# Product-key loop: who builds the left one-hots, who splits off the low halves, and how the constant row enters

## The diff under test

The left one-hots are now written by GpSimd, one comparison of 128 elements per chosen expert pair, from a per-partition index (`ixT`). The low half of the product is now a subtraction on VectorE instead of a subtracting matmul by a negated identity and a ScalarE copy. The constant row of the similarities is now copied into the PSUM bank by ScalarE ahead of the matmuls (`seed`), which add to it, instead of a matmul of its own; its f16 splitting in the preparation is gone. The index tables are kept once instead of twice, each turned by two half-width matmuls. The index conversion goes from VectorE to ScalarE. VectorE's drains between dependent steps become waits for its own semaphores, with other work placed between, and the order within a group is changed on all engines.

```diff
-        shift = c.sb("shift", [P, S], F16)
-        shift_rows = c.sb("shift_rows", [P, P], F16)
+        shift = c.sb("shift", [P, S])
...
-            cat = b.sb("cat", [P, NC, 2, HK], F16)
-            catT = b.sb("catT", [P, 2, NC, P // 2, RUN], F16)
+            cat = b.sb("cat", [P, NC, HK], F16)
+            ixT = b.sb("ixT", [P, 2, P // 2])
+            catT = b.sb("catT", [P, 2, NC - 1, P // 2, RUN], F16)
...
+                    def lefts(v, q):
+
+                        if q == 0:
+                            pool.wait_ge(catT_ready, v + 1)
+
+                        wait_count(pool, built, NB * (v - 1) + q + 1)
+                        for n in range(MQ):
+                            m = q * MQ + n
+                            ins = pool.tensor_scalar(left[:, m // HM, m % HM, :], iota128[:],
+                                                     ixT[:, v % 2, m:m + 1], None, ALU.is_equal)
+                        ins.then_inc(left_ready, 1)
+
+                    for t in steps:
                         for g in range(NG):
...
+                            if g % 2 == 1 and has(t + 2):
+                                lefts(t + 2, g // 2)
...
-                                                   yTp[:, t % RT, yp, h, :], start=(j == 0 and h == 0 and n == 0),
-                                                   stop=False, skip_group_check=True)
+                                                   yTp[:, t % RT, yp, h, :], start=(h == 0 and n == 0),
+                                                   stop=(h == DH - 1 and n == 2))
                         mm.then_inc(o_done, 1)
 
-                    def subtract(t, g):
-
-                        if t == 0 and g == 0:
-                            pe.wait_ge(neg_ready, 1)
-                        pe.wait_ge(high_ready, NG * t + g + 1)
-                        pe.matmul(bank(t, g), neg_ident[:], GP[:, g % RING, 0, :], start=False, stop=True,
-                                  skip_group_check=True).then_inc(rest_ready, 1)
...
+                        pe.wait_ge(left_ready, NB * v + q + 1)
+                        pe.wait_ge(right_ready, 2 * v + h + 1)
...
-                    def similarities(u, s):
+                    def similarities(u, half):
 
                         pe.wait_ge(y_in[u % RT], 16 * (u // RT + 1))
-
-                        wait_count(pe, sim_copied, 2 * u + s)
-
-                        wait_count(pe, catT_ready, u - LEAD + 3)
-                        cols = slice(s * 512, (s + 1) * 512)
+                        pe.wait_ge(seed_ready, 2 * u + half + 1)
+                        cols = slice(half * 512, (half + 1) * 512)
                         for h in range(DH):
                             for n, (wp, yp) in enumerate(PASSES):
-                                pe.matmul(psS[:], yTp[:, u % RT, yp, h, :], wcp[:, wp, h, cols],
-                                          start=(h == 0 and n == 0), stop=False)
-                        pe.matmul(psS[:], shift_rows[:], shift[:, cols], start=False, stop=True).then_inc(sims_done, 1)
-
-                    def turn(u):
-
-                        pe.wait_ge(cat_ready, u + 1)
-                        wait_count(pe, catT_ready, u)
-
-                        wait_count(pe, sim_copied, 2 * min(u - 2 + LEAD, NT))
+                                mm = pe.matmul(psS[:], yTp[:, u % RT, yp, h, :], wcp[:, wp, h, cols],
+                                               start=False, stop=(h == DH - 1 and n == 2), skip_group_check=True)
+                        mm.then_inc(sims_done, 1)
+
+                    def turn(v):
+
+                        pe.wait_ge(cat_ready, v + 1)
+                        wait_count(pe, catT_ready, v)
+
+                        pe.wait_ge(sim_copied, 2 * min(v + 2, NT))
                         for n in range(NC):
-                            mm = pe.transpose(psI[:, n * P:(n + 1) * P], cat[:, n, :, :].rearrange("p s n -> p (s n)"),
-                                              ident16[:])
+                            for s in range(2):
+                                mm = pe.matmul(psS[64 * s:64 * s + 64, n * P:(n + 1) * P], cat[:, n, :], ident16[:],
+                                               start=(n == 0), stop=True, skip_group_check=True)
                         mm.then_inc(cat_turned, 1)
...
+                    pe.matmul(psS[:], ident16[:], wcp[:, 0, 0, 0:512], start=True, stop=True).then_inc(bits_set, 1)
+                    for t in steps:
                         for g in range(NG):
-                            if has(t):
-                                experts(t, g, k, i)
                             if g == 1 and has(t + 2):
                                 turn(t + 2)
                             if g % 2 == 1 and has(t + 1):
                                 build(t + 1, g // 2)
+                            if has(t):
+                                experts(t, g)
                             if g >= LAG and has(t):
-                                combine(t, g - LAG, k)
+                                combine(t, g - LAG)
                             if g < LAG and has(t - 1):
-                                combine(t - 1, NG - LAG + g, 1 - k)
+                                combine(t - 1, NG - LAG + g)
                             if g in (3, 5) and has(t + LEAD):
                                 similarities(t + LEAD, g // 5)
-                            if has(before(t, g, 1)[0]):
-                                subtract(*before(t, g, 1))
-                    run(pe, step)
-                    subtract(NT - 1, NG - 1)
                     for g in range(NG - LAG, NG):
...
-                    def low(t, g):
-
-                        act.wait_ge(rest_ready, NG * t + g + 1)
-                        act.activation(GP[:, g % RING, 1, :], bank(t, g), ACT.Copy).then_inc(parts_ready, 1)
...
+                    def copy_cat(v, s):
+
+                        rows = slice(64 * s, 64 * s + 64)
+                        src = psS[rows, :].rearrange("p (n s m) -> p n s m", n=NC, s=2)[:, :, s, :]
+                        if s == 0:
+                            act.wait_ge(cat_turned, v + 1)
+                            wait_count(act, right_ready, 2 * v - 2)
+                            wait_count(act, left_ready, NB * (v - 1))
+                        act.activation(ixT[rows, v % 2, :], src[:, 0, :], ACT.Copy)
+                        ins = act.activation(catT[rows, v % 2, :, :, :],
+                                             src[:, 1:NC, :].unsqueeze(3).broadcast_to([64, NC - 1, P // 2, RUN]), ACT.Copy)
+                        if s == 1:
+                            ins.then_inc(catT_ready, 1)
+
+                    def seed(u, half):
+
+                        if u == 0 and half == 0:
+                            act.wait_ge(bits_set, 1)
+
+                        wait_count(act, sim_copied, 2 * u + half)
+                        if half == 0:
+                            wait_count(act, catT_ready, u - 1)
+                        act.activation(psS[:], shift[:, half * 512:(half + 1) * 512], ACT.Copy).then_inc(seed_ready, 1)
+
+                    def copy_sims(u, half):
+
+                        act.wait_ge(sims_done, 2 * u + half + 1)
+                        wait_count(act, found, 2 * (u - 1) + half + 1)
+                        act.activation(sim[:, half * 512:(half + 1) * 512], psS[:], ACT.Copy).then_inc(sim_copied, 1)
...
+                    def index_values(u):
+
+                        act.wait_ge(found, 2 * u + 2)
+                        wait_count(act, chosen_ready, u)
+                        act.activation(topf[:].rearrange("p k r -> p r k"), topi[:], ACT.Copy).then_inc(topf_ready, 1)
...
+                            if has(t):
+                                high(t, g)
+                            if g == 2 and has(t + 2):
+                                copy_cat(t + 2, 1)
+                            if g == 2 and has(t + 4):
+                                seed(t + 4, 0)
+                            if g == 4 and has(t + 4):
+                                seed(t + 4, 1)
+                            if g == 4 and has(t + 3):
+                                index_values(t + 3)
...
-                        if stage == 0:
-
-                            dve.wait_ge(catT_ready, u + 1)
-                            wait_count(dve, built, NB * (u - 1) + (NB // 2) * (h + 1))
-                            dve.tensor_tensor(cells(left[:, h]), count(P), row(0, P), ALU.is_equal)
...
+                    def low(t, g):
+
+                        dve.wait_ge(high_ready, NG * t + g + 1)
+                        dve.tensor_tensor(GP[:, g % RING, 1, :], bank(t, g), GP[:, g % RING, 0, :], ALU.subtract
+                                          ).then_inc(parts_ready, 1)
...
+                    def right_hot(v, h):
+
+                        dve.wait_ge(catT_ready, v + 1)
+                        wait_count(dve, built, NB * (v - 1) + (NB // 2) * (h + 1))
```

(192 more changed lines are left out.)

219 lines of the change are left out of this document (66 added, 153 removed).

## The program it belongs to

```python
def _L0_ffn_ref(inputs, gamma, beta, w_q, keys, key_in, key_out):
    ...
    sim = jnp.einsum('pbnhd,hkpd->pbnhk', q, keys)
    s, i = jax.lax.top_k(sim, k)
    sx, sy = (s[0], s[1])
    ix, iy = (i[0], i[1])
    all_scores = (sx[..., :, None] + sy[..., None, :]).reshape(b, n, h, k * k)
    all_idx = (ix[..., :, None] * nk + iy[..., None, :]).reshape(b, n, h, k * k)
    scores, pk = jax.lax.top_k(all_scores, k)
    idx = jnp.take_along_axis(all_idx, pk, axis=-1)
    w_down = key_in[idx]
    w_up = key_out[idx]
    o = jnp.einsum('bnd,bnhkd->bnhk', inputs, w_down)
    o = jax.nn.gelu(o, approximate=False) * jax.nn.softmax(scores, axis=-1)
    return jnp.einsum('bnhk,bnhkd->bnd', o, w_up)
...
x = x + 0.5 * _L0_ffn_ref(_layernorm(x, axis=-1), ...)
x = x + _L0_attn_ref(_layernorm(x, axis=-1), ...)
x = x + 0.5 * _L0_ffn_ref(_layernorm(x, axis=-1), ...)
```

## The kernel as it stood

| | |
|---|---|
| span of the slowest core | 2651.9 us (all cores 2641.5 to 2651.9) |
| TensorE matmul busy | 2316.1 us (87%) |
| VectorE busy | 2084.4 us (79%) |
| ScalarE busy | 1579.9 us (60%) |
| GpSimd busy | 216.6 us (8%) |
| granted TensorE clock, mean | 0.930 to 0.942 of full speed |

### Its profile

The page is one execution under the profiler, slowest core; times in us unless marked ns, Lnnn a source line. Parts: engine busy times, 40 slices in busy tenths (PEclk is TensorE's granted clock), DMA queues, the critical chain, the costliest instruction groups (busy, mean ns, idle before and its releaser), DMA issues. The chain is left out here.

```text
span 2651.9 us, 76490 instructions; the slowest of 8 cores (2641.5 to 2651.9 us)
## 1 busy us (share of the span) xinstructions
PE 2316.1 (87%) x31464; PEld 1655.2 (62%) x31464; DVE 2084.4 (79%) x6698; ACT 1579.9 (60%) x2554; POOL 216.6 (8%) x196
## 2 busy tenths in 40 slices
PE   3489999999999999966999874899999989669996
PEld 3168888888888888833565561788888854333223
DVE  7798888888888888448898847988888646669875
ACT  3467777777777777655656432677777741127772
POOL 2300000000000000002443330000000000010000
PEclk9589999999999999987999985999999989879998
DMA  8301000000000000010000033000000010021101
GB/s 221 114 36 70 7 7 9 7 7 6 7 7 7 7 7 5 3 56 0 1 1 1 1 95 115 4 7 9 7 7 5 3 33 1 14 82 46 39 16 46
DMA packets 63724, 73.72 MB, mean 28 GB/s; under 512 B 30928, under 2 KB 55568, under 8 KB 61968
## 3 DMA queue, kind: packets, MB, share of 16 engines
q1 hardware_dynamic: 63376, 68.84, 8.7%
HBM read 49.64 MB, written 19.19 MB: 26 GB/s over the span
## 5 line engine op out<-in xcount | busy, mean ns | idle before, releaser
L593 PEld LDWEIGHTS peer0b_psO<-peer_yTp,peer_keyin 128*128 128x128 f16 x6144 | 366.8, 98 | 35.9 <-issue 0.6
L593 PE MATMUL peer0b_psO<-peer_yTp,peer_keyin 128*128 128x128 f16 x6144 | 387.2, 220 | 0.0
L618 PE MATMUL peer0b_psX<-peer_keyout,peer0b_GP 128*128 128x256 f16 x3072 | 378.2, 273 | 0.0
L618 PEld LDWEIGHTS peer0b_psX<-peer_keyout,peer0b_GP 128*128 128x128 f16 x3072 | 285.1, 98 | 33.1
L769 DVE TENSOR_TENSOR peer0b_psO<-peer0b_G,peer0b_A 128x512 f32<-128x512 f32 x256 | 178.0, 695 | 119.7 <-ACT peer0b_G L720 119.7
L720 ACT ACTIVATE peer0b_G<-peer0b_psO 128x512 f32<-128x512 f32 x256 | 152.6, 596 | 137.0 <-PE peer0b_psO L593 136.7
L704 ACT ACTIVATE peer0b_GP<-peer0b_psO 128x512 f16<-128x512 f32 x256 | 153.2, 598 | 132.5 <-PE peer0b_psO L603 131.8
L593 PEld LDWEIGHTS peer1b_psO<-peer_yTp,peer_keyin 128*128 128x128 f16 x3072 | 183.5, 98 | 17.5 <-issue 0.3
L593 PE MATMUL peer1b_psO<-peer_yTp,peer_keyin 128*128 128x128 f16 x3072 | 193.7, 220 | 0.0
L618 PE MATMUL peer1b_psX<-peer_keyout,peer1b_GP 128*128 128x256 f16 x1536 | 188.9, 273 | 0.0
L2132 ACT ACTIVATE attb_pt<-attb_psE 128x512 f32<-128x512 f32 x256 | 139.0, 601 | 80.0 <-PE attb_psE L2076 79.5
(11 more groups left out here) (440 smaller groups left out, 4509.0 us busy)
## 6 DMA issues: line engine op xcount, KB each, us to landing
peer_yTp<-yT_scratch SPq DMA_DIRECT2D x48, 128.0 KB, 2.2
all_x<-in_x SPq DMA_DIRECT2D x4, 1024.0 KB, 14.3
peer0a_raw<-in_key_inT SPq DMA_DIRECT2D x16, 256.0 KB, 3.6
yT_scratch<-peer0a_yTh SPq DMA_DIRECT2D x16, 256.0 KB, 3.7
peer0b_G<-in_key_out SPq DMA_DIRECT2D x16, 256.0 KB, 3.0
keys_scratch<-peer_keyin SPq DMA_DIRECT2D x2, 2048.0 KB, 7.8
keys_scratch<-peer_keyout SPq DMA_DIRECT2D x2, 2048.0 KB, 7.5
peer_keyin<-keys_scratch SPq DMA_DIRECT2D x2, 2048.0 KB, 13.9
```

The costliest lines, as they stand in the source:

```text
L593: mm = pe.matmul(bank(t, g)[:, j * P:(j + 1) * P], keyin[:, kp, at:at + P], yTp[:, t % RT, yp, h, :], start=(j == 0 and h == 0 and n == 0) ...
L618: mm = pe.matmul(psX[:, k, 0:D], GP[:, g % RING, gp, j * P:(j + 1) * P], keyout[:, kp, jj * D:(jj + 1) * D], start=(jj == 0 and n == 0), s ...
```

## On the chip

The edit cost 22.6% of the run time.

The changed kernel took 3263.71 us (median of 4 runs, 3250.57 to 3264.63) against 2662.93 us for the kernel before (median of 4 runs). One of those four (2832.88 us) fell in a slower state of the chip and is left out of all that follows, which leaves a median of 2657.16 us. The ratio is 1.2256, 95% interval 1.22 to 1.2313. The kernel is slower by 607 us; 2595 us, a gain, had been forecast.

What follows compares the result with a forecast made beforehand. VectorE was taken as almost the limit: 27.3 + 0.8 + 1.6 = 29.7 us a tile against 31.4, 82 us less over 48 tiles. 2657 - 82 + 12 = 2587, with caution 2595 us; 8 in 10 between 2530 and 2705.

Steps and rivals of the forecast that it cites:

- GpSimd's term: Product-key loop: 64 comparisons of 128 elements a tile on GpSimd, 270 ns each, 17 us a tile, which fits.
- The forecast's own worst case: Loop: comparisons and VectorE hold each other off, 33 us a tile, kernel 2740 us; slower had a chance of 0.26.
- GpSimd and VectorE holding each other off: Loop: some 29 VectorE instructions a tile lengthened by 0 to 0.13 us each, 0 to 3.8 us, likeliest 1.6 us.
- TensorE and VectorE without that limit: Steady loop: TensorE alone about 28.3 us a tile; VectorE 27.3 + 0.8 + 1.6 = 29.7 us instead of 31.4.
- VectorE's work: Loop: loses 4.6 us of one-hots, gains 5.6 us of low halves, saves 1 us elsewhere; stays near 27.3 us a tile.
- its waits: Loop: VectorE waits behind the Exp table change, 0.8 us a tile.
- TensorE alone: Loop: without ten matmuls a tile and some idle time, with four more transposes, about 28.3 us a tile.
- The beginnings of the two loops: Ramps: first lefts take 17 instead of 4.6 us, 24 us in all, perhaps half hidden: 12 us back.

## Afterwards

### Why the prediction was wrong

**The main cause.** GpSimd's 64 comparisons a tile took 43.5 us, more than the 31.4 us that a tile took before, and the loops ran at GpSimd's pace. The number that shows it: the kernel before with nothing but the left one-hots moved to GpSimd took 3259.91 us, the whole change 3263.71 us. With half of the comparisons left out and the rest of the change kept, it took 2615.89 us, less than the 2657 us of the kernel before.

**GpSimd's term: mis-sized, and this is the step that failed.** The forecast took 0.27 us for a comparison, between a 243 ns iota of 128 elements and a 424 ns copy of 272, hence 17 us a tile, "it fits", and took VectorE for the limit of the loop. Measured were 0.597 us (median; those with no VectorE instruction beside them took 596 ns) and 0.679 us on the average from one to the next. The two rows read for it were of other operations: an iota reads nothing, the copy takes no per-partition index, and there was no such `tensor_scalar` of GpSimd in the trace. The nearest there, affine selects of 128 x 128 f32 elements, took 292 to 343 ns each, which would still have fitted. With four forms of the instruction side by side in the changed kernel, the index was worth 70 ns and an element 2.5 ns. The forecast's own worst case took 0.30 us and ended at 2740 us; it rested on the same two rows, and the stated range ended below even that case, at 2705 us. The break-even stood in the profile and was not worked out: 31.4 us / 64 = 0.49 us a comparison, less than twice the 0.27 us that was taken.

The Trainium skill, GPSIMD Engine Reference, section 3.1, gives 1.03 cycles an element for a body of at most two operations, and its engine table in section 4.1 calls one-input work roughly line rate. With the 1.2 GHz used there, 1.03 cycles make an estimate of 0.11 us for 128 elements. This case's trace does not agree: 128 against 64 elements differ by 160 ns, which is 0.32 us for 128. The measurement decides.

**GpSimd and VectorE holding each other off: right in kind, mostly on the wrong side.** The forecast charged VectorE 1.6 us a tile. Measured, VectorE hardly suffers: its product of two SBUF operands went from 695 to 706 ns in the mean (735 ns where nothing but the one-hots had been moved). GpSimd pays: the same comparison has a median of 597 ns, but an average spacing of 0.679 us with VectorE busy 62% of a stretch, and 0.758 us with VectorE busy 88% of it (half of the comparisons). Over 64 comparisons 0.08 us more each is 5 us a tile. Even undisturbed, 64 x 0.597 = 38 us would have been over 31.4, so this contention made the loss larger and did not cause it.

The Trainium skill, SBUF — State Buffer, section "SBUF: two separate sides", says that VectorE with two SBUF inputs and a GpSimd instruction that reads SBUF exclude each other for a whole instruction. The trace agrees on GpSimd's side: single comparisons of the first loop took up to 1678 ns against a median of 597. One that started at 419.70 us took 1551 ns, beside these three instructions of VectorE, each with two SBUF inputs:

```profile
419.57 0.70 DVE L773 TENSOR_TENSOR peer0b_psO<-peer0b_G,peer0b_A 128x512 f32<-128x512 f32 x1 [0.82 <-ACT peer0b_G L681]
420.18 0.68 DVE L872 TENSOR_TENSOR peer0b_pairs<-peer0b_pairs,peer0b_topf 128x1024 f16<-128x1024 f16 x1
420.79 0.78 DVE L801 TENSOR_TENSOR peer0b_right<-peer0b_right,peer0b_catT 128x1024 f16<-128x1024 f16 x1
```

On VectorE's side it does not agree: 247 of the 256 products of the first loop started while a comparison was running, 92 of them with more than 300 ns of it still to come, and the longest product took 865 ns, 163 ns above the longest of the kernel before (702 ns). No product was held until the end of such a comparison. The measurement decides.

**TensorE and VectorE without that limit: the sum came near, the limit was the other engine.** The forecast put VectorE's work at 27.3 us a tile, its waits at 0.8 and the contention at 1.6, together 29.7 us a tile in the steady loop, and TensorE alone at 28.3. With half of the comparisons left out, and so with fewer of them to contend with, the steady stretch took 30.2 us a tile and the kernel 2615.89 us, 41 us less than before where 62 had been forecast. TensorE was the busiest engine: 146.44 of 156 us, 28.3 us a tile, as forecast. VectorE was busy 137.91 us, 26.7 us a tile with the contention in it, against 27.3 + 1.6 in the forecast, and it was idle 17.8 us ahead of the product in the same 156 us, 3.4 us a tile against 0.8. That the sum agrees to 0.5 us is luck: one term was too large and the other too small.

**The beginnings of the two loops: near in the sum, not in the term.** Forecast were 12 us more, from 17 us for the first tile's 64 comparisons; measured were 18 us in the changed kernel (13.7 and 4.5). Those 64 comparisons took 42.8 us in the first loop (118.6 to 161.4 us), and far more of them was hidden behind other work than the forecast assumed.

**What stays open.** With the left one-hots back on VectorE and the rest of the change kept, the kernel took 2800.49 us, 143 us more than before. A wait of TensorE of 3.28 us behind the place where they then stood was seen. With half of the comparisons left out and no one-hots at that place, a wait of 1.25 us a tile remained behind the same step of `right`, so the new order has a share in it. Neither another place nor the old order was tried, so it isn't known whether the rest of the change pays without GpSimd.

### What to carry to other kernels

Before work goes to an idle engine, divide the time of a period by the number of instructions that go there: that break-even price (here 31.4 us / 64 = 0.49 us) has to lie well above the price of the very same form of instruction, and if the trace has none of it, the range must reach across the break-even. Count instructions, not elements: VectorE wrote 32 one-hots in one instruction of 2.286 us, 71 ns each, and GpSimd took 679 ns for each. And an engine that was at 8% of the span can become the one that all wait for, though it is fed on time: look for the 9s in its row.

### What the runs showed of the hardware that was not expected

- A `tensor_scalar` of GpSimd on 128 x 128 f16 elements with a per-partition index took 596 to 597 ns in the median, with a constant 526, over 64 elements 436; subtraction 598. The 128-element iota took 243 ns.
- Contention for SBUF fell far more on GpSimd than on VectorE. Comparisons with no VectorE instruction beside them took 596 ns; the spacing was 0.679 us at a VectorE busy share of 62% and 0.758 us at 88%. VectorE's product took 706 and 701 ns in the mean in these two runs, 735 ns in the old order of the kernel with only the one-hots moved, and 695 ns without GpSimd.
- TensorE lost clock when it waited. The mean granted clock of a stretch of 156 us in the first loop went from 1.00 to 0.87. In the changed kernel's timeline the same 24 matmuls took 1.50 us when TensorE came from work, and 2.74 us behind a build that had waited 2.87 us, about what the lower of its two levels (1.2 instead of 2.4 GHz) gives:

```profile
600.93 1.50 PE L587 MATMUL peer0b_psO<-peer_yTp,peer_keyin 128*128 128x128 f16 x24
...
607.47 1.04 PE L621 MATMUL peer0b_psA<-peer0b_right,peer0b_left 64*128 64x32 f16 x64 [2.87 <-POOL peer0b_left L530]
...
608.43 2.74 PE L587 MATMUL peer0b_psO<-peer_yTp,peer_keyin 128*128 128x128 f16 x24
```

The granted clock was 1.00 in the stretch from 600.90 to 602.50 us and 0.50 from 608.50 to 611.10 us. This made each wait for GpSimd look dearer on TensorE, but did not set the time: GpSimd was full throughout.
